# Two transformer layers with routed experts: results written back into 25 row buffers, and blank rows scattered beside the tokens' rows

## The chip, the cores and the metric

The kernel runs on one core of one Trainium2 chip. The metric is the device time of one execution in microseconds (us). Of the kernel before there are three timed runs: 940.62, 940.5 and 936.46 us, median 940.5. A further execution was taken with the profiler; all rows below are from it.

## The reference, cut to what matters

The input is 2048 tokens (4 sequences of 512) of 256 float32 values. There are two layers, and each adds an attention branch and an expert branch, both of the same normalised tokens, to the stream:

```python
xn = _layernorm(x, axis=-1)
x = x + _L0_attn_ref(xn, ...) + _L0_ffn_ref(xn, ...)   # linear attention; 32 experts, 8 per token, and a shared one
xn = _layernorm(x, axis=-1)
x = x + _L1_attn_ref(xn, ...) + _L1_ffn_ref(xn, ...)   # gated recurrence; 8 experts, 2 per token, and a shared one
```

The expert branch of the first layer, where the change lies:

```python
combine = _route(x, router_weight, e_bias)       # (2048, 32): weights of the 8 chosen experts, zero elsewhere
def body(acc, ws):
    wg, wu, wd, cw = ws
    h = jax.nn.silu(x @ wg.T) * (x @ wu.T)       # 256 -> 176
    return (acc + cw[:, None] * (h @ wd.T), None)
acc, _ = jax.lax.scan(body, jnp.zeros_like(x), (Wg, Wu, Wd, combine.T))
shared = jax.nn.silu(x @ sWg.T) * (x @ sWu.T) @ sWd.T
return (acc + shared).reshape(orig)
```

## The kernel before

**Blocks of rows.** Only the chosen pairs of token and expert are computed. The rows of a token (256 values, 32 weights and a row number, 289 words) are sorted by expert into a table in DRAM, `xg[0]`, so that each block of 128 rows belongs to one expert. With 16,384 pairs and up to 31 half-filled blocks there are 159 blocks in the first layer (NB0) and 39 in the second. VectorE computes the sorted place of each pair (`place`, L1394). GpSimd (POOL) then writes the rows with 128 indirect scatters (`scatter_rows`, L604), 8 passes of 16; pass n holds each token's n-th lowest expert, so low experts are complete early.

**Blank rows.** The unused rows at the end of an expert's last block must hold zeros and a row number beyond the tokens. SP blanks the 31 blocks that may lie behind all rows (L504). For the rest POOL scatters, before the first pass, 4 x 128 blank chunks of 8 rows over the end of each expert's last block (L617 to L623), waits until they have landed, and only then scatters rows over some of them. The index of a chunk comes from three VectorE instructions in `place` (L1407 to L1412).

**The path of a block.** SP loads block g into one of 14 buffers of `xb` (RING, `block_rows`, L469). TensorE (PE) turns it (L896), multiplies by the expert's gate and up weights (L905), turns the hidden tile (L922) and multiplies by the down weights (L931). ScalarE (ACT) copies what PE turned, applies silu, and copies the result into one of 13 buffers of `yb` (`block_result`, L1193). VectorE (DVE) weights the hidden tile (L1605). POOL adds the result rows in DRAM with an accumulating indirect DMA (`add_rows`, L608), to one of three sum buffers `accs` in turn; an add waits for the last one to the same buffer. Buffer g of `xb` holds the row numbers for the add, so SP loads block g + 14 only when add g has landed.

**What sets the order.** Each engine's program is a written list; semaphores order them. SP's list matters most here: after six row loads it issues, for g = 0, 1, 2 ..., the load of block g + 6 and then whatever else has been put at that g: down weights of eight experts at a time (`D_CHUNKS`, at g = 2 and 8, and one chunk before g = 0), and from g = 8 on the gate and up weights of one expert each (nine of them, the last of the 32). SP stops wherever a wait is not met, and what is behind it stops too. All its DMAs go through one queue. The rows of blocks below 32 (CAREFUL) wait only for as many passes as their expert needs.

**Ahead of the blocks.** Loads, norm, routing, placement; then PE computes the shared expert (16 tiles) and the linear attention while POOL scatters. SP waits for the blank scatters before it fills the sum buffers with zeros (16 DMAs, L506 to L511) and writes the blank rows of the second layer's table (5 DMAs, L512). The first add is issued behind the last scatter.

**After the blocks.** The three sums are loaded and added, and the second layer goes the same way with 39 blocks and two sum buffers, its recurrence interleaved with the blocks on PE.

Of the kernel before, what the change touches and what calls it, by code (L numbers as in the profile page):

```python
# [7 lines left out]
F32 = mybir.dt.float32  # L8
# [37 lines left out]
RING, AHEAD = 14, 6  # L46
# [8 lines left out]
YB_RING = 13  # L55
# [10 lines left out]
D_CHUNKS = (0, 8), (8, 16), (16, 24), (24, E0)  # L66
D_CHUNK_AT = {2: 2, 8: 3}
LATE_EXPERT_AT = 8
# [27 lines left out]
C_NAT0 = C_SUB + 1  # L96
# [21 lines left out]
EARLY_ADDS, ADD_EVERY = 1, 16  # L118
# [14 lines left out]
def build(nc, x_nat, w_attn, sh_gu0, sh_dn0, wgu0, wdn0, vecs, rows, consts, wgu1, wdn1, sh_gu1, sh_dn1, w_kq,  # L133
          w_og, out):
    with ExitStack() as ctx:
# [28 lines left out]
        BUF_AT = RING_AT + 16192  # L164
        BESIDE_AT = BUF_AT + 6144
        SMALL_AT = BESIDE_AT + 14080

# [11 lines left out]
        yb = buf("yb", [P, YB_RING, D])  # L179
# [16 lines left out]
        blank_idx = small("blank_idx", [P, ENDS], U32)  # L196
        table = small("table", [1, COLS0], I32)
# [10 lines left out]
        blank = region(BUF_AT, BESIDE_AT)  # L208
# [6 lines left out]
        end_of = early("end_of", [P, ENDS, P // CHUNKS])  # L215
        end_sum = early("end_sum", [P, ENDS])
# [29 lines left out]
        before_rows = region(RING_AT, BUF_AT)  # L246
# [29 lines left out]
        gates_a = region(RING_AT, BUF_AT)("gates_a", [P, GATES_RING, SHARED])  # L276
# [27 lines left out]
        xg = [nc.dram_tensor(f"xg{n}", (blocks * P, ROW), F32).ap() for n, blocks in enumerate((NB0, NB1))]  # L304
        accs = [nc.dram_tensor(f"accs{a}", (ROWS, D), F32).ap() for a in range(ACCS0 + ACCS1)]

        x_in = [sem(f"x_in{c}") for c in range(NBLK)]
# [16 lines left out]
        sums_early = [sem(f"sums_early{q}") for q in range(NBLK)]  # L324
# [6 lines left out]
        fin_in = [sem(f"fin_in{q}") for q in range(NBLK)]  # L331
# [119 lines left out]
        def _(sp):  # L451
            def tokens_in(c):
                sp.dma_start(acc[:, 4 * c:4 * c + 4, :], x_nat[blk(c), :].rearrange("(p j) d -> p j d", j=4))\
                    .then_inc(x_in[c], 16)
# [14 lines left out]
            def block_rows(g):  # L469
# [17 lines left out]
            def blank_blocks(n, low, high):  # L487
                for at in range(low * CHUNKS, high * CHUNKS, P):
                    many = min(P, high * CHUNKS - at)
                    sp.dma_start(chunks_of(n)[at:at + many, :], blank_rows[0:many].rearrange("p r w -> p (r w)"))\  # L490
                        .then_inc(xg_blank[n], 16)
# [14 lines left out]
            sp.wait_ge(ends_blank, 16 * ENDS)  # L506
# [25 lines left out]
            for g in range(NB0):  # L532
# [14 lines left out]
                if 0 <= g - CLOSED_AT < 2 * NBLK and (g - CLOSED_AT) % 2 == 0:  # L547
# [4 lines left out]
                    rows_by_chunk(acc, accs[0], slice(4 * q, 4 * q + 4), sums_early[q])  # L552
# [18 lines left out]
            for q in range(NBLK):  # L571
                rows_by_chunk(fin_b, accs[ACCS0 + 1], slice(4 * q, 4 * q + 4), fin_in[q])
# [10 lines left out]
        def _(pool):  # L583
# [6 lines left out]
            v.tensor_copy(tok_id, cst[:, C_NAT0:C_NAT0 + NT]).then_inc(ids_made, 1)  # L590
            v.memset(ones[:], 1.0)
# [25 lines left out]
            pool.wait_ge(ids_made, 3)  # L617
# [1318 lines left out]
```

## Time and profile before

The profiled execution took 940.82 us. Its span, from the first to the last instruction, is 939.0 us; the rest lies around it.

| engine | busy us | share of the span |
|---|---|---|
| PE (TensorE matmul) | 825.0 | 88% |
| POOL (GpSimd) | 490.2 | 52% |
| DVE (VectorE) | 357.8 | 38% |
| ACT (ScalarE) | 315.1 | 34% |

On the chain of waits that ended last PE has 61%, POOL 15%, DMA 9%. The largest groups are PE's L916 (20%) and L940 (15%), then POOL's scatters L605 (13%) and the adds (DMA, 5%).

| stage | us from the span's start |
|---|---|
| norm, routing, placement | 0 to 70 |
| scatters on POOL | 76.8 to 241.8 |
| shared expert and attention on PE | 71.5 to 213.6 |
| 159 blocks of the first layer on PE | 218.6 to 636.0 |
| sums, norm, second layer's shared part | 636 to 765 |
| 39 blocks and recurrence | 765 to 926 |
| last sums and store | 926 to 939 |

How to read a row of a timeline: start, duration, engine, line, operation, tile written <- tiles read, count. In brackets stands how long the engine was idle before it and who released it. PEclk and the granted clock are shares of full speed: 1.00 is TensorE's upper level, 0.50 the lower.

### The profile page before, as it was taken

Reading aid. Unit: us, or ns where it says so; the run is one execution under the profiler, and the core shown is the slowest. Engines: PE = TensorE matmul, PEld = TensorE weight load, DVE = VectorE, ACT = ScalarE, POOL = GpSimd, SP = SyncE. Lnnn points to the kernel's source line nnn. Section 1 sums busy time; section 2 is a strip of 40 time slices with the busy share of each in tenths; the row PEclk is TensorE's granted clock in tenths of the full one; section 3 lists DMA queues with packets and bytes.
Section 4 is the critical chain, followed back from the end, with each engine's and each line's share of the span. In section 5 each row is a group of like instructions: output and inputs, shape, how many; then the busy total and the mean of one; then the engine's idle time right before and its main releaser. Section 6 shows DMA issues by size and latency. Waiting matters only on the chain.

```text
span 939.0 us, 14771 instructions
## 1 busy us (share of the span) xinstructions
PE 825.0 (88%) x3722; PEld 577.6 (62%) x3722; DVE 357.8 (38%) x1065; ACT 315.1 (34%) x846; POOL 490.2 (52%) x383
## 2 busy tenths in 40 slices
PE   2969997977699999999999999990598989999993
PEld 2726764664466666666666666660455766777772
DVE  4552226662122323323233232333445623233446
ACT  4321221112133333333333333330641133344542
POOL 4115777777537766666666656652204726433330
PEclk9999998998899999999999999995799999999997
DMA  9429998378798866666766678668401336533335
GB/s 365 185 104 373 386 321 305 114 242 237 208 225 171 143 118 110 116 112 109 118 110 114 115 182 157 105 147 252 136 0 64 114 115 102 96 64 52 41 105 190
DMA packets 76908, 148.45 MB, mean 158 GB/s; under 512 B 10375, under 2 KB 61191, under 8 KB 73991
## 3 DMA queue, kind: packets, MB, share of 16 engines
q0 software_dynamic: 36768, 54.39, 31.2%
q1 hardware_dynamic: 39487, 91.03, 30.5%
q10 hardware_dynamic: 576, 2.10, 0.7%
q8 instruction: 38, 0.62, 0.3%
q14 instruction: 39, 0.32, 0.1%
HBM read 69.51 MB, written 77.96 MB: 157 GB/s over the span
## 4 chain that ended last, share of the span: by engine, by line
PE 61%; POOL 15%; DMA 9%; issue 7%; DVE 5%; ACT 2%; SPq 0%; ACTq 0%; DVEq 0%; POOLq 0%
PE banks L916 20%; PE banks L940 15%; POOL xg L605 13%; DMA accs<-yb,xb 5%; PE banks L901 4%; PE banks L927 4%; PE banks L690 2%; PE banks L758 2%; DMA xb<-xg 2%; PE banks L783 2%; PE banks L738 2%; POOL accs L613 2%; PE banks L678 1%; PE banks L984 1%; PE banks L1052 1%
## 5 line engine op out<-in xcount | busy, mean ns | idle before, releaser
L613 POOL DMA_INDIRECT accs<-yb,xb x198 | 308.8, 1560 | 254.5 <-ACT yb L1199 193.4
L916 PE MATMUL banks<-wgu,xt 128*128 x636 | 235.4, 466 | 0.3 <-ACT xt L1185 0.3
L1610 DVE SCALAR_TENSOR_TENSOR hid<-sg,xb,banks 128x176 f32<-128x176 f32 x198 | 78.7, 398 | 358.6 <-ACT sg L1191 358.6
L605 POOL DMA_INDIRECT xg<-tok,slot_int x160 | 157.9, 987 | 99.5 <-issue 50.3
L940 PE MATMUL banks<-wd,ht 88*128 x636 | 183.5, 382 | 1.2 <-DVE ht L1603 1.2
L1185 ACT COPY xt<-banks 128x256 f32<-128x256 f32 x198 | 73.7, 372 | 245.9 <-PE banks L901 245.9
L901 PE MATMUL banks<-cst,xb 128*128 128x128 f32 x396 | 108.8, 277 | 16.9 <-DMA xb<-xg 15.4
L940 PEld LDWEIGHTS banks<-wd,ht 88*128 88x128 f32 x636 | 97.3, 193 | 41.8 <-issue 26.9
L916 PEld LDWEIGHTS banks<-wgu,xt 128*128 128x128 f32 x636 | 97.7, 193 | 40.3 <-issue 25.8
L927 PE MATMUL banks<-cst,hid 128*88 128x128 f32 x396 | 108.0, 274 | 0.0
L1199 ACT COPY yb<-banks 128x256 f32<-128x256 f32 x198 | 73.7, 372 | 84.2 <-PE banks L940 81.6
L901 PEld LDWEIGHTS banks<-cst,xb 128*128 128x128 f32 x396 | 56.2, 143 | 60.9 <-DMA xb<-xg 18.4
L1603 DVE COPY ht<-banks 88x256 f32<-88x256 f32 x198 | 83.3, 420 | 9.3 <-PE banks L927 9.3
L1191 ACT ACTIVATE sg<-banks 128x176 f32<-128x176 f32 x198 | 64.0, 323 | 2.6 <-PE banks L916 2.5
L916 PE MATMUL banks<-gu,xt 128*128 x156 | 56.8, 462 | 0.4 <-ACT xt L1185 0.4
L927 PEld LDWEIGHTS banks<-cst,hid 128*88 128x88 f32 x396 | 48.3, 122 | 11.9 <-DVE hid L1610 0.4
L669 PE MATMUL banks<-cst,tok 128*128 128x128 f32 x64 | 13.7, 387 | 42.6 <-ACT tok L1097 37.6
L758 PE MATMUL banks<-shd,sh_t 128*128 128x256 f32 x192 | 48.0, 387 | 1.1 <-ACT sh_t L1123 1.1
L940 PE MATMUL banks<-dn,ht 88*128 x156 | 44.7, 381 | 1.0 <-DVE ht L1603 0.8
L738 PE MATMUL banks<-shw,xn 128*128 128x352 f32 x128 | 45.3, 478 | 0.0
L758 PEld LDWEIGHTS banks<-shd,sh_t 128*128 128x128 f32 x192 | 37.4, 196 | 12.2 <-ACT sh_t L1123 1.6
L669 PEld LDWEIGHTS banks<-cst,tok 128*128 128x128 f32 x64 | 11.3, 205 | 44.7 <-ACT tok L1097 32.4
(216 smaller groups left out, 866.6 us busy)
## 6 DMA issues: line engine op xcount, KB each, us to landing
xb<-xg SPq DMA_DIRECT2D x198, 144.5 KB, 2.9
accs<-zeros SPq DMA_DIRECT2D x16, 544.0 KB, 10.6
xg<-blank_rows SPq DMA_DIRECT2D x7, 1156.0 KB, 17.9
wd<-in_wdn SPq DMA_DIRECT2D x4, 1408.0 KB
wgu<-in_wgu SPq DMA_DIRECT2D x1, 5280.0 KB, 18.6
accs<-yb,xb POOLq DMA_INDIRECT x198, 3.8
wgu<-in_wgu SPq DMA_DIRECT2D x9, 352.0 KB, 5.5
wgu<-in_wgu SPq DMA_DIRECT2D x1, 2816.0 KB, 26.5
```

The lines of the kernel that those rows point to most:

```text
L605: pool.indirect_dma_start(xg[n], bass.IndirectOffsetOnAxis(ap=(slot_int1 if n else slot_int)[:, t, k:k + 1], axis=0), tokw[:, t, :], None) ...
L613: pool.indirect_dma_start(accs[a], bass.IndirectOffsetOnAxis(ap=xb[:, g % RING, ROW_ID:ROW].bitcast(U32), axis=0), yb[:, g % YB_RING, :], ...
L738: mm = pe.matmul(bank[2 * (t % 2) + 1][:, 0:SHARED], xn[:, k, t % NT * P:(t % NT + 1) * P], w[:, k, :], start=k == 0, stop=k == 1)
L758: mm = pe.matmul(bank[5 + t % 2][:, 0:D], sh_t[:, t % 2, c, :], w[:, c, :], start=c == 0, stop=c == SC - 1, skip_group_check=True)
L901: mm = pe.transpose(bank[4][:, k * P:(k + 1) * P], rows_of(g)[:, k * P:(k + 1) * P], eye)
L916: mm = pe.matmul(bank[2 + g % 2][:, 0:2 * F0], xt[:, g % 2, k, :], w[:, bass.ds(expert[g], 1), k, :].rearrange("p a n -> p (a n)"), start= ...
L927: mm = pe.transpose(bank[6][0:FH, c * P:(c + 1) * P], hb_[:, g % 2, c * FH:(c + 1) * FH], eye)
L940: mm = pe.matmul(bank[7][:, 0:D], ht[:, g % 2, c, :], w, start=c == 0, stop=c == 1, skip_group_check=True)
L1185: v.copy(xt[:, g % 2].rearrange("p k n -> p (k n)"), bank[4][:, 0:D]).then_inc(xt_done, 1)
L1199: v.copy(yb[:, g % YB_RING, :], bank[7][:, 0:D]).then_inc(y_done, 1)
L1603: v.tensor_copy(ht[:, g % 2].rearrange("p c n -> p (c n)"), bank[6][0:FH, 0:D]).then_inc(ht_done, 1)
L1610: v.scalar_tensor_tensor(out=hb_[:, g % 2, :], in0=sg[:, g % 2, :], scalar=weight, in1=bank[2 + g % 2][:, F0:2 * F0], op0=ALU.mult, op1=AL ...
```

## The change

- The ring of row buffers has 25 places in place of 14. `yb` is gone: ACT copies a block's result over the first 256 words of its own row buffer, and the add reads it from there. ACT's waits for a free result buffer and for the zero fills are gone.
- Down weights come in one chunk of eight experts (as before) and six of four, the first of these before g = 0, the others at g = 2, 5, 8, 11 and 14. The nine late experts start at g = 10.
- Placement runs behind the last two routing steps. A new function, `find_ends`, computes for each expert which chunks of 8 blank rows hold no row of a token, and which rows of the one shared chunk are blank. The index of anything else points to spare rows behind the table. So blanks and token rows are never written to the same place, and need no order.
- POOL starts with the scatters. The four blank scatters stand behind pass 0, two scatters of single blank rows (`pad_rows`) behind pass 1. All adds stand behind all scatters (one stood there before as well, behind the last scatter).
- SP does not wait for the blank scatters ahead of the zero fills. The second layer's blank rows come from a DRAM constant and are stored at g = 40.
- In the second layer the first load into a buffer that overlaps the shared expert's tiles waits until those are done. Some semaphores are shared, and memory is laid out anew.

```diff
-RING, AHEAD = 14, 6
+RING, AHEAD = 25, 6
-YB_RING = 13
-D_CHUNKS = (0, 8), (8, 16), (16, 24), (24, E0)
-D_CHUNK_AT = {2: 2, 8: 3}
-LATE_EXPERT_AT = 8
+D_CHUNKS = ((0, 8),) + tuple((low, low + 4) for low in range(8, E0, 4))
+D_CHUNK_AT = {2: 2, 5: 3, 8: 4, 11: 5, 14: 6}
+LATE_EXPERT_AT = 10
+BLANK1_AT = 40
...
+                if g == BESIDE_SLOT1:
+                    sp.wait_ge(sh_dn_mm, 2 * NT)
                 sp.dma_start(rows_of(g), xg[n][b * P:(b + 1) * P, :]).then_inc(xb_in[g % RING], 16)
...
             blank_blocks(0, FULL, NB0)
             experts_in(0)
-            sp.wait_ge(ends_blank, 16 * ENDS)
             for a in range(1, ACCS0 + ACCS1):
...
-            blank_blocks(1, 0, NB1)
             sp.wait_ge(filled, 16 * FILLED)
-            sp.wait_ge(xg_blank[1], 16 * BLANK_STORES[1])
+            sp.wait_ge(xg_blank[0], 16 * BLANK_STORES[0])
+            sp.wait_ge(ends_blank, 16 * (ENDS + 2))
...
+                if g == BLANK1_AT:
+                    blank_blocks(1, 0, NB1)
...
                 pool.indirect_dma_start(accs[a], bass.IndirectOffsetOnAxis(
-                    ap=xb[:, g % RING, ROW_ID:ROW].bitcast(U32), axis=0), yb[:, g % YB_RING, :], None, compute_op=ALU.add)\
+                    ap=xb[:, g % RING, ROW_ID:ROW].bitcast(U32), axis=0), rows_of(g)[:, 0:D], None, compute_op=ALU.add)\
                     .then_inc(added_to[a], 16)
...
-            pool.wait_ge(ends_found, 1)
-            for i in range(ENDS):
-                pool.indirect_dma_start(chunks_of(0), bass.IndirectOffsetOnAxis(ap=blank_idx[:, i:i + 1], axis=0),
-                                        blank_rows[:].rearrange("p r w -> p (r w)"), None).then_inc(ends_blank, 16)
-            pool.wait_ge(ends_blank, 16 * ENDS)
             pool.wait_ge(w_done, 2)
             pool.wait_ge(placed, 1)
             for n in range(TOPK0):
                 if n >= 2:
                     pool.wait_ge(passes[n % 2], PASS * (n // 2))
-                if n == TOPK0 - 1:
-                    pool.wait_ge(filled, 16 * FILLED)
-                    pool.wait_ge(acc_st, 16 * BATCH)
                 for t in range(NT):
                     scatter_rows(0, t, TOPK0 - 1 - n, passes[n % 2])
-                    if n == TOPK0 - 1 and t % ADD_EVERY == ADD_EVERY - 1 and t // ADD_EVERY < EARLY_ADDS:
-                        add_rows(t // ADD_EVERY)
-            for g in range(EARLY_ADDS, NB0):
+                if n == 0:
+                    pool.wait_ge(ends_found, 2)
+                    for i in range(ENDS):
+                        pool.indirect_dma_start(chunks_of(0), bass.IndirectOffsetOnAxis(
+                            ap=blank_idx[:, i:i + 1], axis=0), blank_rows[:].rearrange("p r w -> p (r w)"), None)\
+                            .then_inc(ends_blank, 16)
+                if n == 1:
+                    pool.wait_ge(ends_blank, 16 * ENDS)
+                    for i in range(2):
+                        pool.indirect_dma_start(xg[0], bass.IndirectOffsetOnAxis(ap=pad_idx[:, i:i + 1], axis=0),
+                                                pad_rows[:, i, :], None).then_inc(ends_blank, 16)
+            pool.wait_ge(filled, 16 * FILLED)
+            pool.wait_ge(acc_st, 16 * BATCH)
+            for g in range(NB0):
...
             def block_result(g):
                 act.wait_ge(d_mm, g + 1)
-                if g == 0:
-                    act.wait_ge(filled, 16 * FILLED)
-                if g >= YB_RING:
-                    act.wait_ge(added_to[ACC_OF[g - YB_RING]], 16 * (adds_before(g - YB_RING) + 1))
-                v.copy(yb[:, g % YB_RING, :], bank[7][:, 0:D]).then_inc(y_done, 1)
+                v.copy(rows_of(g)[:, 0:D], bank[7][:, 0:D]).then_inc(y_done, 1)
...
+            def find_ends():
...
+                link(v.scalar_tensor_tensor(out=pads[:], in0=bases[:], scalar=-1.0, in1=bank[6][:, D:D + E0],
+                                            op0=ALU.add, op1=ALU.add))
+                for j, a in enumerate((ends, pads)):
+                    v.tensor_tensor(end_of[:, j].rearrange("p (i g) -> p i g", i=ENDS),
+                                    a[:].rearrange("p (i g) -> p i g", i=ENDS), sel, ALU.mult)
...
+                v.tensor_tensor(blank_idx[:], k, dump, ALU.add).then_inc(ends_found, 1)
+                v.tensor_tensor(pad_idx[:], r, dump8, ALU.add).then_inc(ends_found, 1)
...
             count_up(0)
-            place(0)
             route0(0, 5)
             route0(1, 5)
+            place(0)
+            dve.wait_ge(ids_made, 4)
+            find_ends()
             block_experts(0)
             shared_tiles(0, beside_tile0)
```

## Rows read from the trace of the kernel before

**Rows 1.** Busy time by stretch: start:end, length, busy us (count) per engine, clock, DMA share, GB/s.

```profile
98.00:136.00 38.00, 37.43 (x161) 27.53 (x160) 8.92 (x19) 9.26 (x20) 28.83 (x31) 1.00 0.98 356
...
218.60:273.50 54.90, 43.63 (x175) 28.39 (x176) 11.22 (x29) 15.47 (x45) 30.05 (x28) 0.88 0.85 222
273.50:636.00 362.50, 361.30 (x1735) 250.67 (x1733) 111.42 (x290) 138.92 (x432) 230.37 (x150) 1.00 0.73 131
```

**Rows 2.** Timeline of PE, 231 to 281 us: first turn of blocks 5, 6, 9, 15, 16, 19.

```profile
231.75 0.27 PE L901 MATMUL banks<-cst,xb 128*128 128x128 f32 x1
...
238.81 0.44 PE L901 MATMUL banks<-cst,xb 128*128 128x128 f32 x1 [4.40 <-DMA xb<-xg]
...
252.75 0.48 PE L901 MATMUL banks<-cst,xb 128*128 128x128 f32 x1 [4.55 <-DMA xb<-xg]
...
270.91 0.33 PE L901 MATMUL banks<-cst,xb 128*128 128x128 f32 x1 [1.40 <-DMA xb<-xg]
...
273.49 0.27 PE L901 MATMUL banks<-cst,xb 128*128 128x128 f32 x1
...
280.98 0.27 PE L901 MATMUL banks<-cst,xb 128*128 128x128 f32 x1
```

**Rows 3.** Timeline of SP's DMA issues, 221 to 255 us (xb: row loads, wd: down weights).

```profile
221.49 0.42 SPq L466 DMA_DIRECT2D wd<-in_wdn  x1
224.01 2.64 SPq L482 DMA_DIRECT2D xb<-xg  x3
226.69 0.53 SPq L466 DMA_DIRECT2D wd<-in_wdn  x1
227.27 5.15 SPq L482 DMA_DIRECT2D xb<-xg  x5
...
253.56 0.41 SPq L466 DMA_DIRECT2D wd<-in_wdn  x1
...
254.39 0.43 SPq L482 DMA_DIRECT2D xb<-xg  x1
```

**Rows 4.** Timeline of DVE, placement to the first shared product.

```profile
59.59 0.69 DVE L1403 TENSOR_TENSOR over<-banks,cst 128x512 f32<-128x512 f32 x1 [10.22 <-PE banks L705]
...
61.29 0.19 DVE L1409 TENSOR_TENSOR end_of<-ends,cst 128x32 f32<-128x32 f32 x1
...
61.88 0.19 DVE L1413 TENSOR_TENSOR bases<-ends,n_blocks 128x32 f32<-128x32 f32 x1
...
65.86 0.58 DVE L1378 TENSOR_TENSOR rep<-mask,score 128x256 f32<-128x256 f32 x1
...
70.21 0.38 DVE L1430 TENSOR_SCALAR is_end<-ends,cst 128x32 f32<-128x32 f32 x2
...
70.96 0.52 DVE L1460 TENSOR_TENSOR sh_h<-sh_s,banks 128x352 f32<-128x352 f32 x1
```

**Rows 5.** Timeline of PE: the first turn of the shared expert.

```profile
71.54 0.90 PE L747 MATMUL banks<-cst,sh_h 128*128 128x128 f32 x3 [8.36 <-DVE sh_h L1460]
```

**Rows 6.** Timeline of POOL: first two scatters (L605), and adds (L613).

```profile
76.82 0.96 POOL L605 DMA_INDIRECT xg<-tok,slot_int  x1 [9.01 <-DMA xg<-blank_rows,blank_idx]
78.09 0.97 POOL L605 DMA_INDIRECT xg<-tok,slot_int  x1 [0.31 <-issue]
...
241.84 1.61 POOL L613 DMA_INDIRECT accs<-yb,xb  x1 [0.30 <-issue]
...
253.85 1.55 POOL L613 DMA_INDIRECT accs<-yb,xb  x1 [6.66 <-DMA accs<-yb,xb]
...
281.42 1.55 POOL L613 DMA_INDIRECT accs<-yb,xb  x1 [0.30 <-issue]
283.28 1.55 POOL L613 DMA_INDIRECT accs<-yb,xb  x1 [0.30 <-issue]
```

**Rows 7.** DMA issues of 98 to 136 us: count, size of one, median us to landing.

```profile
xg<-blank_rows SPq DMA_DIRECT2D x4, 1156.0 KB, 21.6
xg<-blank_rows SPq DMA_DIRECT2D x1, 1011.5 KB, 32.4
```

More of the change, by code:

```diff
@@ L95 @@
 C_SUB = C_SEL + P // CHUNKS
-C_NAT0 = C_SUB + 1
+C_SEL8 = C_SUB + 1
+C_S8 = C_SEL8 + CHUNKS
+C_DUMP = C_S8 + 1
+C_DUMP8 = C_DUMP + ENDS
+C_NAT0 = C_DUMP8 + 2
 C_NAT1 = C_NAT0 + NT
@@ L117 @@
 CAREFUL, TOGETHER = 32, 2
-EARLY_ADDS, ADD_EVERY = 1, 16
+BESIDE_SLOT = 23
+BESIDE_SLOT1 = next(g for g in range(NB0, ALL_BLOCKS) if g % RING >= BESIDE_SLOT)
+BLANK1_AT = 40
 TABLE_AT = 2
@@ L196, in build @@
         blank_idx = small("blank_idx", [P, ENDS], U32)
+        pad_idx = small("pad_idx", [P, 2], U32)
         table = small("table", [1, COLS0], I32)
@@ L207, in build @@
         sh_t = beside("sh_t", [P, 2, SC, P])
-        blank = region(BUF_AT, BESIDE_AT)
+        blank = region(ZEROS_AT, BESIDE_AT)
         zeros = blank("zeros", [P, FILL // FILLS])
@@ L214, in build @@
         blank_rows = early("blank_rows", [P, CHUNK, ROW])
-        end_of = early("end_of", [P, ENDS, P // CHUNKS])
-        end_sum = early("end_sum", [P, ENDS])
+        pad_rows = early("pad_rows", [P, 2, ROW])
+        pads = early("pads", [P, E0])
+        end_of = early("end_of", [P, 2, E0])
+        end_of8 = early("end_of8", [P, 2, E0])
+        end_sum = early("end_sum", [P, 2, ENDS])
+        end_sum8 = early("end_sum8", [P, 2, 2])
+        chunk_of = early("chunk_of", [P, 2, ENDS])
+        row_of = early("row_of", [P, 3, 2])
         shw0 = early("shw0", [P, KD, 2 * SHARED])
@@ L303, in build @@
         e_col1 = lower("e_col1", [P, 1])
-        xg = [nc.dram_tensor(f"xg{n}", (blocks * P, ROW), F32).ap() for n, blocks in enumerate((NB0, NB1))]
+        xg = [nc.dram_tensor(f"xg{n}", (many, ROW), F32).ap()
+              for n, many in enumerate((NB0 * P + ENDS * P * CHUNK + 2 * P, NB1 * P))]
         accs = [nc.dram_tensor(f"accs{a}", (ROWS, D), F32).ap() for a in range(ACCS0 + ACCS1)]
-        x_in = [sem(f"x_in{c}") for c in range(NBLK)]
+        quarter_in = [sem(f"quarter_in{c}") for c in range(NBLK)]
         const_in = sem("const_in")
@@ L1421, in place @@
                 v.tensor_scalar(ints[:], tops[:, :, 0:k], -1.0, None, ALU.add).then_inc(placed, 1)
+            def find_ends():
+                eight = P // CHUNKS
+                sel = cst[:, C_SEL:C_SEL + eight].unsqueeze(1).to_broadcast([P, ENDS, eight])
+                sel8 = cst[:, C_SEL8:C_SEL8 + CHUNKS].unsqueeze(1).to_broadcast([P, 2, CHUNKS])
+                dump, dump8 = cst[:, C_DUMP:C_DUMP + ENDS], cst[:, C_DUMP8:C_DUMP8 + 2]
+                link(v.scalar_tensor_tensor(out=pads[:], in0=bases[:], scalar=-1.0, in1=bank[6][:, D:D + E0],
[3 more added lines that the diff above has]
+                                    a[:].rearrange("p (i g) -> p i g", i=ENDS), sel, ALU.mult)
+                    last = v.tensor_tensor(end_of8[:, j].rearrange("p (i g) -> p i g", i=2),
+                                           a[:].rearrange("p (i g) -> p i g", i=2), sel8, ALU.mult)
+                link(last)
+                v.tensor_reduce(end_sum[:], end_of[:].rearrange("p j (i g) -> p j i g", i=ENDS), AX_X, ALU.add)
+                link(v.tensor_reduce(end_sum8[:], end_of8[:].rearrange("p j (i g) -> p j i g", i=2), AX_X, ALU.add))
+                k, whole = chunk_of[:, 0], chunk_of[:, 1]
+                r, mine, left = row_of[:, 0], row_of[:, 1], row_of[:, 2]
+                v.tensor_scalar(k, end_sum[:, 0], float(CHUNKS), cst[:, C_SUB:C_SUB + 1], ALU.mult, ALU.add)
+                link(v.tensor_scalar(r, end_sum8[:, 1], cst[:, C_S8:C_S8 + 1], None, ALU.add))
+                v.scalar_tensor_tensor(out=whole, in0=k, scalar=float(CHUNK), in1=end_sum[:, 1], op0=ALU.mult,
+                                       op1=ALU.is_ge)
+                v.scalar_tensor_tensor(out=mine, in0=end_sum8[:, 0], scalar=float(P), in1=r, op0=ALU.mult,
+                                       op1=ALU.is_gt)
+                link(v.scalar_tensor_tensor(out=left, in0=end_sum8[:, 0], scalar=-float(P), in1=r, op0=ALU.mult,
+                                            op1=ALU.add))
+                v.tensor_scalar(pad_rows[:, :, ROW_ID].bitcast(U32), left, float(T + P), None, ALU.add)
+                v.tensor_tensor(k, k, dump, ALU.subtract)
+                link(v.tensor_tensor(r, r, dump8, ALU.subtract))
+                v.tensor_tensor(k, k, whole, ALU.mult)
+                link(v.tensor_tensor(r, r, mine, ALU.mult))
+                v.tensor_tensor(blank_idx[:], k, dump, ALU.add).then_inc(ends_found, 1)
+                v.tensor_tensor(pad_idx[:], r, dump8, ALU.add).then_inc(ends_found, 1)
@@ L1858, in _constants @@
     c[:, C_SUB] = p % CHUNKS - CHUNKS
+    c[:, C_SEL8:C_SEL8 + CHUNKS] = np.arange(CHUNKS)[None] == p[:, None] // CHUNK
+    c[:, C_S8] = p % CHUNK
+    c[:, C_DUMP:C_DUMP + ENDS] = NB0 * CHUNKS + p[:, None] + P * np.arange(ENDS)
+    c[:, C_DUMP8:C_DUMP8 + 2] = NB0 * P + ENDS * P * CHUNK + p[:, None] + P * np.arange(2)
     tile = np.arange(NT)[None]
@@ L1862, in _constants, with _blank_chunks @@
     return c
+def _blank_chunks():
+    rows = np.zeros((P, CHUNK, ROW), np.float32)
+    pad = T + np.arange(P)[:, None] % CHUNKS * CHUNK + np.arange(CHUNK)
+    rows[:, :, ROW_ID] = pad.astype(np.uint32).view(np.float32)
+    return rows.reshape(P, CHUNK * ROW)
 def _by_place(a):
```

44 lines of the change are left out of this document (19 added, 25 removed).

## The prediction

> **What bounds the kernel now.** I read the busy time by stage first, then TensorE's timeline where the first layer's blocks begin, then SP's and POOL's timelines of that stretch, last the stretch in which the scatters are prepared. By stage: from 273.5 to 636.0 us PE is busy for 361.30 of 362.50 us, and from 218.6 to 273.5 for 43.63 of 54.90 at a granted clock of 0.88 [rows 1]. So the long block phase is PE's own, and only its first 55 us have room in them. A block takes (280.98 - 273.49) / 3 = 2.497 us there [rows 2]. Block 5 is turned at 231.75, so block 15 is due at 231.75 + 10 x 2.497 = 256.7; it comes at 270.91 [rows 2]. 14.2 us are lost: 4.40 + 4.55 + 1.40 = 10.35 in waits for a row load (blocks 6, 9 and 15, counting two turns to a block), and 3.9 in the slower clock behind them (the turn takes 0.44 and 0.48 us there and 0.27 elsewhere: the lower of the two levels).
>
> Why the row loads were late is in SP's timeline. Block 6 was issued in the run at 224.01, block 9 at 227.27, and they landed 14 and 25 us later. Both are below the ring's 14 buffers, so no add was awaited. Each stood in SP's queue behind a 1408 KB chunk of down weights, issued at 221.49 and 226.69 [rows 3]. Only block 15 was also held by the ring, since its buffer came free with add 1; it then waited behind the chunk of 253.56, from 254.39 to 270.9. So the early bound is the load queue, with the ring behind it.
>
> **The change part by part.** The sum is made against the profiled execution's 940.82 us (span 939.0 and 1.8 around it), 0.3 above the median of 940.5.
>
> *Start of the blocks.* VectorE stands idle for 10.22 us before placement begins at 59.59 [rows 4]. The two weight steps (65.86 to 70.21, 4.35 us) move into that idle time and cost nothing while it exceeds 4.35. Placement loses three instructions (61.29 to 61.88, 0.59 us) and ends at about 65.3. The new search for ends and pads has 19 instructions; at the 0.20 us of those three, 3.8 us (at 0.15 to 0.23: 2.9 to 4.4). The expert column takes 0.75 as before (70.21 to 70.96). The first shared product on VectorE then starts at 65.3 + 3.8 + 0.75 = 69.8, not 70.96, and PE, which waits 8.36 us for it [rows 5], goes on 1.2 us earlier (0.6 to 2.1). Everything from there to the first block is a chain of PE, ACT and VectorE that the change leaves alone, so all of it moves by 1.2.
>
> *Scatters.* The first can start at about 66.2 in place of 76.82, 10.6 us sooner, because it no longer waits until blanks have landed [rows 6]. Four blank scatters and two pad scatters now stand between the passes: 6 x 1.27 = 7.6 us (78.09 - 76.82 is one step). The first add comes at 241.84 - 10.6 + 7.6 = 238.8, 3 us sooner. It is off PE's path: with 25 buffers block 25 is the first to need an add. If the ring were still 14, 3 us would be all that this gives.
>
> *Zero fills and tail blanks.* The fills no longer wait for the blank scatters and go out ahead of 60 us, in a stretch where DMA moves little. SP has no other work until 135. Worth nothing for PE, either way.
>
> *Result buffers.* The copy of a result has the same shape, and ACT loses waits that held nothing long. Nothing.
>
> *Row loads.* This is the term that counts. SP no longer stops at block 14, and sends 25 row loads, six chunks of 704 KB (not three of 1408) and nine single experts of 352 KB in one run. Prices: between the landings of blocks 6 and 9 lie one chunk and three row loads, 252.75 - 238.81 = 13.9 us; less 3 x 0.5 a chunk is 12.4, half a chunk 6.2. For a row load of 144.5 KB and an expert of 352 KB there are two bounds. At the best rate of a full queue, 356 GB/s [rows 1], they take 0.4 and 1.0 us. At the rate of the late stretch itself (1408 + 434 KB in 13.9 us, 132 KB per us) they take 1.1 and 2.7. I take 0.5 and 1.2, near the low end: both loads have 128 rows, as those behind the fast row have, and a chunk has 88.
>
> PE's due times, moved by 1.2: block 9 240.5, block 15 255.5, block 18 263.0, block 21 270.5, block 24 278.0. Arrivals: block 9 has the same bytes ahead of it as block 6 had, and three rows more, 238.8 - 1.2 + 1.5 = 239.1, in time. Block 15 has what block 9 had and six rows more: 252.75 - 1.2 + 3.0 = 254.6, in time by 0.9. Block 18: half a chunk, two experts and three rows more, 254.6 + 6.2 + 2.4 + 1.5 = 264.7, late by 1.7. Block 21: half a chunk, three experts, three rows, 276.0, late by 3.8 after the 1.7. Block 24: three experts and three rows, 281.1, due at 283.5 by then. So 5.5 us of waits stay, and about 1 us of slow clock behind the longer one (3.9 / 3 each, above). Block 24 is turned at 278.0 + 5.5 + 1 = 284.5. Before it came at 270.91 + 9 x 2.497 = 293.4. The gain is 8.9 us.
>
> *Adds.* Three are in flight, one to each sum buffer. The first three took 253.85 - 241.84 = 12.0 us together; at 281 they are 1.86 us apart [rows 6], faster than PE's 2.497. At 12 us for three, add k lands at about 250 + 4.0k, and block 25 + k is due at 287 + 2.5k; with 6 us for the load and for turning two blocks ahead, (37 - 6) / 1.5 gives some 20 adds of slack.
>
> *Blank rows of the second layer.* Five stores, 4 x 1156 + 1011.5 KB, went out at about 100 us and the last took 32.4 us to land [rows 7]. They now stand behind the load of block 46, which waits for add 21 (4.0 apart to about 282, add 8, then 1.86: about 305 us). PE is then at block 32; the load of block 47, behind the stores, is due 37 us later. The cover is 37 against 32.4 us, and what exceeds it would be paid one for one. I take nothing; the bounds are 0 and some 5 us.
>
> *After 300 us* nothing in PE's order is altered: the second layer's loads come after the same waits, and its blocks already ran without a stall.
>
> Sum: 940.8 - 8.9 = 931.9; forecast **932 us**.
>
> **Rivals.**
> *No wait stays.* With 0.4 for a row and 1.0 for an expert block 21 is late by about 3; if the chunk is cheaper too, because scatters end 3 us earlier, none is. Gain 293.4 - 278.0 = 15.4: 925.4. For it: blocks 9 and 15 come out in time by my own prices. Against it: six chunks still carry the same bytes, and the nine experts move ahead to join them.
>
> *The queue stays the limit.* With 0.8 and 1.8 (the middle between the bounds) block 15 is late by 0.9, block 18 by 5, block 21 by 12; block 24 comes near 292, gain 1 to 2: 936 to 940. For it: DMA engines were 0.85 busy in the stretch [rows 1]. Against it: that share includes scatters, which end sooner.
> The Trainium skill, DMA: Bandwidth & Descriptors, section on why a DMA increments its semaphore by 16, says that a copy runs on the largest number of engines, up to 16, that divides its slowest dimension. By that an 88-row chunk has 11 of 16, in halves as in wholes, so halving would shorten no engine's share of the queue. The 0.85 while PE waited for loads agrees with engines left idle beside full ones. The same page's rules for kernel authors want 1 MiB or more per DMA, which 704 KB is below, and its fit puts about 2.0 us of fixed time on each; by that, three more DMAs would cost up to 6 us, an estimate, if nothing overlapped. SP's three row loads went out within 2.64 us [rows 3], so fixed parts can overlap.
>
> *Slower: the adds become the bound.* A row buffer now stays taken until its add has landed. If the burst of loads, and then the blank stores, keep three adds at 12 us (4.0 each against 2.497), PE runs into the ring. The slack of some 20 adds is used up at about 330 us; add 21 lands at 334, and with the blank stores behind it the pace would hold until 366. PE would lose 1.5 us on each of nine adds, 14 us: about 946. It decides from the point where adds are still 4 us apart at 330. Against it: 1.86 at 281 to 283, in the middle of the same expert loads.
>
> **How the numbers follow.** Forecast (two short waits stay, 928 to 935) 0.45; no wait stays (924 to 928) 0.25; the queue stays the limit (935 to 940) 0.21; slower 0.07; something else 0.02. About 0.5%, 4.7 us, is what a measurement of this kernel can tell from no change. Faster by more than that (below 936.1): 0.45 + 0.25 and a small part of the third, 0.74. Within it: 0.19. Slower: 0.07. The range from 924.5 to 939 leaves out the slowest case, the top of the third and the edge of the second, not quite 0.2.
>
> **What would show it.** On PE's timeline: no wait at blocks 6 and 9, waits of 1 to 4 us near blocks 18 and 21, block 24 near 284.5. First add near 239; VectorE's first shared product near 69.8. None of the 32 us of blank stores visible on PE near 305 to 345. I am wrong if the waits for row loads still sum to 10 us between 218 and 290, if PE waits for rows between 300 and 380, or if the stage from 300 to the end is not as long as before.

## The result, and the profile after

The changed kernel takes 928.14 us (median of 4 runs, 926.95 to 932.23) beside 939.63 for the kernel before: a ratio of 0.9882 [0.9853, 0.9912]. In a later job on one chip it was 929.34 beside 937.72, 0.9910 [0.9870, 0.9950]. Every ratio is taken over undisturbed runs, which leaves out one run of e5 below, at 933.70 us. The forecast was 932.

The profiled execution took 928.9 us, span 927.1: 11.9 less than before. First the busy time by stretch in the changed kernel (columns as in [rows 1]).

```profile
98.00:136.00 38.00, 37.43 (x158) 27.02 (x157) 9.57 (x21) 8.43 (x18) 28.86 (x31) 1.00 0.48 163
218.25:273.36 55.11, 52.15 (x235) 35.19 (x235) 14.99 (x39) 20.31 (x60) 31.05 (x27) 0.94 0.98 262
273.36:623.54 350.18, 348.98 (x1674) 241.96 (x1674) 107.51 (x279) 134.32 (x417) 228.13 (x149) 1.00 0.77 144
```

Against [rows 1] the gain is all in the second line. PE is busy for 52.15 of the first 55 us of the blocks, where it was busy for 43.63, while the DMA engines are 0.98 busy in place of 0.85 and move 262 GB/s in place of 222. Behind that, PE idles for 1.20 us in 350, as before (362.50 - 361.30). The first line shows the blank stores gone from 98 to 136 us: DMA share 0.48 for 0.98, at no cost or gain to PE.

PE's timeline, changed kernel: the first turn of the shared expert, of blocks 0, 5, 21 and 24, and the first product behind the sums.

```profile
68.92 0.90 PE L767 MATMUL banks<-cst,sh_h 128*128 128x128 f32 x3 [6.07 <-DVE sh_h L1503]
...
218.25 0.69 PE L921 MATMUL banks<-cst,xb 128*128 128x128 f32 x2 [5.92 <-DMA xb<-xg]
...
231.17 0.27 PE L921 MATMUL banks<-cst,xb 128*128 128x128 f32 x1
...
273.36 0.33 PE L921 MATMUL banks<-cst,xb 128*128 128x128 f32 x1 [2.07 <-DMA xb<-xg]
...
280.93 0.27 PE L921 MATMUL banks<-cst,xb 128*128 128x128 f32 x1
...
646.22 1.97 PE L689 MATMUL banks<-cst,tok 128*128 128x128 f32 x8 [22.68 <-ACT tok L1117]
```

The waits at blocks 6, 9 and 15 [rows 2] are gone. One is left, 2.07 us at block 21. From block 0 to the end of the last down product 405.3 us pass in place of 417.4.

The ledger of these two executions, in us: block 0 comes 0.4 earlier; the block stage is 12.1 shorter; from its end to the first product behind the sums 22.7 pass in place of 26.3, 3.6 less; and from there to PE's last product 268.1 in place of 264.0, 4.1 more. 0.4 + 12.1 + 3.6 - 4.1 = 12.0. The prediction had 1.2 for the first term, 7.7 for the second (its 8.9 less that 1.2) and nothing for the last two, so the first, third and fourth had to be told from chance.

### The profile page after: what moved, and what is told of

It reads as the page before. It is cut to its first block, busy times and chain, and to the rows that moved or that the text cites. A ratio compares the mean times of both kernels' runs of the same rounds, so it can differ in the third digit from the quotient of the medians.

```text
span 927.1 us, 14608 instructions
## 1 busy us (share of the span) xinstructions
PE 826.2 (89%) x3722; PEld 579.6 (63%) x3722; DVE 359.3 (39%) x1081; ACT 315.4 (34%) x846; POOL 493.0 (53%) x386
## 4 chain that ended last, share of the span: by engine, by line
PE 68%; POOL 12%; DVE 5%; issue 5%; DMA 5%; ACT 2%; SPq 2%; DVEq 0%; ACTq 0%; POOLq 0%
PE banks L936 23%; PE banks L960 17%; POOL xg L622 12%; PE banks L921 4%; PE banks L947 4%; DMA xb<-xg 3%; PE banks L710 2%; PE banks L778 2%; PE banks L758 2%; PE banks L803 2%; PE banks L698 2%; PE banks L1004 1%; PE banks L1072 1%; PE banks L1076 1%; PE banks L1050 1%
## 5 line engine op out<-in xcount | busy, mean ns | idle before, releaser
L630 POOL DMA_INDIRECT accs<-xb x198 | 309.0, 1560 | 244.4 <-ACT xb L1215 157.9
L1215 ACT COPY xb<-banks 128x256 f32<-128x256 f32 x198 | 73.9, 373 | 82.5 <-PE banks L960 82.5
L689 PEld LDWEIGHTS banks<-cst,tok 128*128 128x128 f32 x64 | 11.3, 205 | 41.2 <-ACT tok L1117 28.8
## 6 DMA issues: line engine op xcount, KB each, us to landing
xg<-in_blank SPq DMA_DIRECT2D x4, 1156.0 KB, 11.9
```

The costliest lines, as they stand in the source:

```text
L630: pool.indirect_dma_start(accs[a], bass.IndirectOffsetOnAxis(ap=xb[:, g % RING, ROW_ID:ROW].bitcast(U32), axis=0), rows_of(g)[:, 0:D], Non ...
L1215: v.copy(rows_of(g)[:, 0:D], bank[7][:, 0:D]).then_inc(y_done, 1)
```

## The experiments

**Which part made the gain.** Theory A: the load queue alone made the old waits, so the halved chunks are the change that counts. Theory B: the number of row buffers is. Four kernels undo one part, the other, both, or do one alone. e1 (whole chunks):

```diff
-D_CHUNKS = ((0, 8),) + tuple((low, low + 4) for low in range(8, E0, 4))
-D_CHUNK_AT = {2: 2, 5: 3, 8: 4, 11: 5, 14: 6}
+D_CHUNKS = (0, 8), (8, 16), (16, 24), (24, E0)
+D_CHUNK_AT = {2: 2, 8: 3}
```

> The changed kernel, with the down weights of layer 1 again in four chunks of 8 experts, loaded at blocks 2 and 8 (25 row buffers, no ring, adds after all scatters: unchanged). In this kernel's profile blocks 6, 9, 15 and 18 begin without a wait and only block 21 waits for its rows (2.07 us). Theory A (the load queue alone made the old waits: a 1.4 MB chunk and 1.0 MB of weights stand ahead of the row loads): the waits at blocks 6 and 9 come back at about 4 us each, the wait at block 21 may go, since fewer loads stand ahead of it; block 24 at 286 to 289 instead of 280.9, the time 934 to 937. Theory B (the ring of 14 buffers made them): nothing changes at blocks 6 and 9, block 24 stays at 281 and the time at 928.

e2 (ring of 14):

```diff
-RING, AHEAD = 25, 6
+RING, AHEAD = 14, 6
-BESIDE_SLOT1 = next(g for g in range(NB0, ALL_BLOCKS) if g % RING >= BESIDE_SLOT)
+BESIDE_SLOT1 = NB0 + 14
```

> The changed kernel with 14 row buffers in place of 25, so that the rows of block g wait for the add of block g - 14 (the chunks of 4 experts stay). Theory A (load queue): no wait at blocks 6 and 9 (their buffers are fresh, as in the kernel before); but an add is the last user of a buffer now, the first add is at 239 and the ninth at 264, so the load of block 14's rows, issued six blocks ahead, stands behind the first add, and SP with it: first long wait between blocks 14 and 20, time 930 to 936. Theory B (the number of buffers is what the gain comes from): 936 to 940, with waits already at blocks 6 and 9.

e3 is both edits:

> The changed kernel with both undone: 14 row buffers and four chunks of 8 experts. Results still go into the row buffers and the adds still follow all scatters. Theory A (load queue): near the run with whole chunks, a few us above it if the adds release the buffers late: 936 to 942. Theory B (ring): the same as the run with 14 buffers. If the parts add, this run's time less the changed kernel's is the sum of the two single differences; if one wait covers the other, it is less.

e8 is the kernel before with the changed kernel's `D_CHUNKS`, `D_CHUNK_AT` and `LATE_EXPERT_AT`, and nothing else of the change:

> The kernel before with one part of the change alone: the down weights in chunks of 4 experts at blocks 2, 5, 8, 11, 14 and the late experts from block 10. The result ring, 14 row buffers, blanking beside the scatters and the order of the adds stay as before. Theory A (load queue): this alone takes the waits of 1.9, 2.0 and 1.4 us at blocks 6, 9 and 15 away (4.40, 4.55 less the pitch, 1.40), block 24 near 284 to 287 instead of 293.5, time 930 to 934. Theory B (ring): still 937 to 940.

Measured, with the kernel before at 937.75 us: e1 934.47, ratio 0.9961 [0.9928, 0.9994]; e2 935.69, 0.9970 [0.9935, 1.0005]; e3 939.78, 1.0038 [1.0009, 1.0066]; e8 937.10, 0.9994 [0.9966, 1.0021]. Beside the kernel before, each is worth 0 to 4 us or costs 2. But e1, e2 and e3 also hold the rest of the change (blank rows beside the scatters, no `yb`, all adds behind all scatters), so the two parts are read against e3, which has neither. In shares of the kernel before, the buffers then take away 0.8% (e1), the chunks 0.7% (e2), and both together 1.6 or 1.3% (the changed kernel's two jobs), each good to about 0.4%. By time the parts add, as far as the runs can tell, which is the test written down for e3.

So neither theory holds in full. Theory A's times came true in e1, e2 and e3, and so did its waits at blocks 6 and 9 in e1 and none there in e2. But the buffers are worth as much as the chunks there, and in e8 theory A had 930 to 934 and theory B 937 to 940. Theory B failed in e1 and e2. The timelines show where SP and PE wait. PE in e1, the turns that waited:

```profile
237.20 0.33 PE L921 MATMUL banks<-cst,xb 128*128 128x128 f32 x1 [1.82 <-DMA xb<-xg]
...
251.46 0.48 PE L921 MATMUL banks<-cst,xb 128*128 128x128 f32 x1 [6.14 <-DMA xb<-xg]
```

These are blocks 6 and 9: with 25 buffers but whole chunks the two waits of [rows 2] are back, and only block 15's stays away. It stays away in e3 too, with 14 buffers, so its absence is not shown to be the buffers' work. Now e8, PE's waiting turns:

```profile
265.29 0.33 PE L901 MATMUL banks<-cst,xb 128*128 128x128 f32 x1 [0.81 <-DMA xb<-xg]
...
268.71 0.33 PE L901 MATMUL banks<-cst,xb 128*128 128x128 f32 x1 [0.68 <-DMA xb<-xg]
...
278.33 0.48 PE L901 MATMUL banks<-cst,xb 128*128 128x128 f32 x1 [4.20 <-DMA xb<-xg]
```

Blocks 6, 9 and 15 are in time here, and the waits have moved to blocks 18, 19 and 21. SP's issues in e8 and POOL's adds in e8, the same 20 us:

```profile
255.72 0.32 SPq L482 DMA_DIRECT2D xb<-xg  x1
...
265.14 0.33 SPq L482 DMA_DIRECT2D xb<-xg  x1
265.51 0.41 SPq L466 DMA_DIRECT2D wd<-in_wdn  x1
265.97 0.33 SPq L462 DMA_DIRECT2D wgu<-in_wgu  x1
267.69 0.33 SPq L482 DMA_DIRECT2D xb<-xg  x1
...
276.26 0.33 SPq L482 DMA_DIRECT2D xb<-xg  x1
```

```profile
256.68 1.56 POOL L613 DMA_INDIRECT accs<-yb,xb  x1 [2.97 <-ACT yb L1199]
...
265.80 1.55 POOL L613 DMA_INDIRECT accs<-yb,xb  x1 [3.52 <-DMA accs<-yb,xb]
...
277.21 1.55 POOL L613 DMA_INDIRECT accs<-yb,xb  x1 [5.41 <-DMA accs<-yb,xb]
```

With 14 buffers the landing of an add releases both the next add to its sum and a row load, and all that is queued behind that row load: these three adds start 0.7 to 1.0 us after an SP issue, and the last two had waited for an add to land (the first is put down to ACT). So the chunk behind row 20 goes out at 265.51 and block 21's rows at 267.69. In the changed kernel they go out at 250.49 and 251.47:

```profile
226.16 2.68 SPq L497 DMA_DIRECT2D xb<-xg  x3
...
233.86 2.27 SPq L497 DMA_DIRECT2D xb<-xg  x2
...
243.71 0.33 SPq L497 DMA_DIRECT2D xb<-xg  x1
...
250.49 0.41 SPq L479 DMA_DIRECT2D wd<-in_wdn  x1
...
251.47 3.04 SPq L497 DMA_DIRECT2D xb<-xg  x1
```

These are the row loads of blocks 9, 15, 18 and 21 (the first of each line) and the chunk ahead of the last. Block 21's rows land 21.8 us after their issue here and 10.6 us after it in e8, so the queue is still long where the ring does not hold SP.

e2 stops in the same way: SP needs 15.40 us for three row loads from 226.94, and PE waits 1.79 and 4.26 us at blocks 18 and 21. So with the chunks halved it is the ring that stops SP in e8 and e2, and with 25 buffers but whole chunks it is the queue that delays the rows in e1. This table gives each profiled execution (turn of block 0; from there to the end of the last down product; from there to the first product behind the sums; from there to PE's last product; the row-load waits over 0.4 us behind block 1).

| kernel | median us | block 0 | block stage | sums | rest | waits at blocks (us) |
|---|---|---|---|---|---|---|
| before | 937.7 | 218.6 | 417.4 | 26.3 | 264.0 | 6, 9, 15 (4.40, 4.55, 1.40) |
| e8, before with the chunks | 937.1 | 219.1 | 411.6 | 25.0 | 268.8 | 18, 19, 21 (0.81, 0.68, 4.20) |
| e3, both undone | 939.8 | 217.7 | 414.3 | 24.4 | 267.8 | 6, 9 (2.45, 4.93) |
| e1, whole chunks | 934.5 | 219.7 | 414.4 | 25.3 | 264.2 | 6, 9 (1.82, 6.14) |
| e2, ring of 14 | 935.7 | 213.9 | 412.6 | 26.2 | 267.5 | 18, 21, 47 (1.79, 4.26, 0.52) |
| changed | 928.1 | 218.3 | 405.3 | 22.7 | 268.1 | 21 (2.07) |
| changed, again | 929.3 | 216.1 | 403.6 | 24.8 | 267.9 | none |
| e4, rows early | 926.0 | 213.1 | 410.6 | 24.3 | 264.5 | 12, 18, 21 (1.09, 0.85, 3.42) |
| e5, ends late | 926.4 | 215.3 | 404.2 | 24.7 | 264.5 | 21 (0.90) |
| e6, weights spread | 927.9 | 217.8 | 403.8 | 24.0 | 268.6 | none |
| e7, e4 to e6 together | 913.1 | 208.8 | 401.3 | 23.4 | 264.5 | 9 (0.50) |
| e11, e7 with 12 rows | 913.4 | 209.9 | 400.6 | 23.1 | 268.3 | none |

Beside the kernel before, the block stage is 3.0 shorter in e1, 5.9 in e8, and 12.1 and 13.8 in the changed kernel. Beside e3 it is no shorter in e1, 1.7 in e2, and 9.0 and 10.7 in the changed kernel. So by the block stage the whole is more than its parts, and by time it isn't. One profile stands for each kernel, and they are not all typical: e1's is the slowest of its ten runs, 3.8 us above their median, and that of the kernel before took 940.82 us, 3.1 above the median of 31 runs in this job. Nor do the timed runs of e8 (at most 0.34% faster) bear out its 5.9, or those of e3, 2 us above the kernel before, its 3.1. How the gain splits, and whether the two parts help each other, isn't settled. What is shown is that the waits move, and that the halved chunks, worth 0.6 us on the kernel before, are worth some 4 to 7 us beside the rest of the change (e3 to e2, e1 to the changed kernel). Why they are worth so little in e8 isn't shown; its row-load waits still sum to 5.7 us beside 10.35 before.

**What of the ledger is chance, and what else holds PE.** The second job ran the changed kernel again beside three edits, on one chip.

> The changed kernel as it is, on the same chip as the three runs beside it, as their yardstick; it was 928.1 with a ratio to the kernel before of 0.9882 [0.9853, 0.9912]. If the gain is the change's own, the ratio falls within 0.985 to 0.992 again, and in the trace blocks 6, 9, 15 and 18 begin without a wait and the last down product ends within 1 us of 405 us behind the first block's turn. If the first profile was lucky in its order of transfers, waits turn up at other blocks and the block stage takes 408 us and more.

It was 929.34 us, ratio 0.9910, and its block stage is 403.6 us without one wait. So the 2.07 us at block 21 belong to that execution, and not to every execution of the kernel.

e4 (rows early) moves the first six row loads ahead of the attention's stores:

```diff
+            for g in range(AHEAD):
+                block_rows(g)
             for b in range(BATCH):
                 sp.wait_ge(attn_added, 4 * b + 4)
...
-            for g in range(AHEAD):
-                block_rows(g)
...
                     if g >= 2:
                         pe.wait_ge(hid_done, g - 1)
+                    if g == 0:
+                        pe.wait_ge(attn_added, 4 * BATCH)
```

> The changed kernel with the first six blocks' row loads issued ahead of the stores of the attention sum (and the first up product made to wait for the last of the attention's adds, which the stores did until now). Theory (TensorE stands 5.92 us ahead of the first block because its rows are asked for only when the last attention sum is stored): the wait at the first block goes from 5.92 to under 2 us, every later block comes 4 to 5 us earlier while the row loads keep up, and the time falls by 4 to 5 us against the changed kernel's on the same chip. Rival (the row loads are the limit of the first 21 blocks whenever they begin, since the weights of layer 1 share the engines): the waits only move behind the first block, to blocks 6 to 21, and the time stays within 2 us.

925.96 us, 0.9865 [0.9823, 0.9906]; 3.4 below the changed kernel, with intervals that overlap. Block 0 starts with no wait at 213.07, but the row loads lose what was won. PE in e4, the first and the longest of the new waits, and its busy time from 265 to 275 us:

```profile
242.74 0.33 PE L921 MATMUL banks<-cst,xb 128*128 128x128 f32 x1 [1.09 <-DMA xb<-xg]
...
270.62 0.48 PE L921 MATMUL banks<-cst,xb 128*128 128x128 f32 x1 [3.42 <-DMA xb<-xg]
```

```profile
265.00:275.00 10.00, 6.58 (x23) 4.13 (x22) 1.52 (x4) 1.93 (x6) 4.64 (x3) 0.74 0.99 272
```

With DMA at 0.99, PE is busy for 6.58 of 10 us at a granted clock of 0.74: the wait of 3.42 us at block 21, and the lower level behind it. The rival came true in part.

e5 (ends late) moves `find_ends` behind the first shared product on DVE:

```diff
+                if t == 0:
+                    dve.wait_ge(ids_made, 4)
+                    find_ends()
...
-            dve.wait_ge(ids_made, 4)
-            find_ends()
```

> The changed kernel with the list of row ends worked out on VectorE beside the first shared tile in place of ahead of it (19 instructions, 2.65 us in the trace). Theory (what VectorE does ahead of sh_h stands on TensorE's path): the wait before the first shared turn goes from 6.07 to about 3.4 us, the first block's turn comes 2 to 2.6 us earlier, the time falls by 2 to 2.6. Rival (the lead is lost before the blocks, as 2.2 of the change's 2.6 us were between the first shared turn and the first block): the first block at 217.5 to 218.5, the time within 1 us.

PE in e5:

```profile
66.76 0.44 PE L767 MATMUL banks<-cst,sh_h 128*128 128x128 f32 x2 [3.43 <-DVE sh_h L1503]
```

The wait is 2.64 us shorter, as the theory has it; block 0 comes at 215.3 beside 216.1. The time, 926.44 us or 0.9867 [0.9791, 0.9942], cannot tell 2.6 us.

e6 (weights spread) is

```diff
-D_CHUNK_AT = {2: 2, 5: 3, 8: 4, 11: 5, 14: 6}
-LATE_EXPERT_AT = 10
+D_CHUNK_AT = {2: 2, 6: 3, 10: 4, 14: 5, 18: 6}
+LATE_EXPERT_AT = 13
```

> The changed kernel with the down weights' chunks at blocks 2, 6, 10, 14 and 18 in place of 2, 5, 8, 11 and 14, and the late experts from block 13 in place of 10. Theory (the one wait that is left, 2.07 us at block 21, is the queue of these loads, which come faster than the engines carry them): block 21 begins without a wait, block 24 at 278 to 279 instead of 280.9, the time falls by 2. Rival (the bytes have to come by then whatever their order): the wait moves to a block between 21 and 26, the time within 1 us; if a late weight load itself comes too late, TensorE waits on wd or wgu at blocks 16 to 28 and the time rises.

927.86 us, 0.9887 [0.9847, 0.9927], block stage 403.8: no difference that the runs can tell, since the kernel beside it had no wait to lose. What it bought is slack: block 21's rows, issued at 243.44, land 19.6 us later, 8.0 us ahead of the block's turn at 271.00. In the changed kernel's second profile they land 0.4 us ahead.

**The three together.** e7 is e4, e5 and e6 in one kernel. e11 has 12 row loads ahead too (`AHEAD = 12`, with `D_CHUNK_AT = {1: 2, 4: 3, 8: 4, 12: 5, 16: 6}`, `LATE_EXPERT_AT = 6`, `BLANK1_AT = 34`). The text on record names block 15 for e4's wait; counted from block 0 in its timeline it is block 21.

> The changed kernel with the three edits of the last job together: six row loads ahead of the attention's stores, the row ends worked out beside the first shared tile, and the weights of layer 1 spread out (chunks at blocks 2, 6, 10, 14, 18, late experts from block 13). Measured alone: 925.96, 926.44 and 927.86 us, the changed kernel 929.34 beside them. Theory A (the starts add up, and the spread weights take away the 3.42 us wait that came back at block 15 when the blocks began earlier): first block at 210 to 211, block stage 404 to 406 us, time 919 to 922. Theory B (with the blocks 5 us earlier the engines cannot bring rows and weights in time, whatever their order): block stage 408 to 412, time 924 to 927.

> As the run beside it, but 12 row loads ahead of the attention's stores in place of 6, so that 0.87 MB more are moved while DMA is half busy (0.53 to 0.63 between 205 and 215 us). The row load of block g + 12 is issued where that of g + 6 was; the weights keep their places among the rows (chunks behind rows 13, 16, 20, 24, 28, late experts behind rows 18 to 26). Theory A (the queue of 220 to 275 us is the limit once the blocks begin earlier, about 250 GB/s in this stretch): 0.87 MB less in it are 3.5 us, so no wait over 1 us stays, block stage 404 us, time 918 to 921 and not above the run with 6. Theory B (12 row loads at 190 to 205 us hold up the attention's stores or the scatters): the last attention sum's store and block 12 come later, time at or above that of the run with 6.

e7 took 913.11 us, 0.9712 [0.9680, 0.9745], and e11 913.37, 0.9707 [0.9669, 0.9745]. Both are 15 to 18 us below the changed kernel (the latter by the ratios), and theory A's 919 to 922 was too high. Of the 14.4 us between the profiled executions of e7 (912.43) and of the changed kernel's second job (926.86), 7.3 are at block 0 and 2.3 in the block stage. The other 4.8 lie in the sums and the rest, which no edit touched. For e11, at 916.33, it is 6.2 and 3.0, and 1.3 in those two. PE's first block turns in e7, then its busy time by stretch:

```profile
208.76 0.38 PE L921 MATMUL banks<-cst,xb 128*128 128x128 f32 x2
209.69 0.41 PE L921 MATMUL banks<-cst,xb 128*128 128x128 f32 x2 [0.55 <-ACT xt L1207]
211.80 0.27 PE L921 MATMUL banks<-cst,xb 128*128 128x128 f32 x1
```

```profile
208.76:273.36 64.60, 63.12 (x300) 42.96 (x300) 19.28 (x50) 25.11 (x75) 40.48 (x36) 1.00 0.93 265
273.36:610.09 336.73, 335.53 (x1611) 232.77 (x1610) 103.72 (x269) 129.35 (x402) 226.77 (x147) 1.00 0.77 145
```

The clock is 1.00 from block 0 on, and block 2 turns 3.0 us behind block 0. In the changed kernel's second profile that took 5.2 us (216.08 to 221.29), at the lower level. This is 2.2 of the 2.3 us by which e7's block stage is below 403.6, and it was in no expectation. e4's 3.42 us wait at block 21 is gone: its rows land 6.0 us ahead of the turn at 260.00. The spread weights are the likely cause, as in e6 by itself, since e5's edit only makes the blocks earlier; no run has e4 and e5 without e6. Moving 12 rows early instead of 6 gave nothing more in time.

## Why the prediction was right or wrong

**Start of the blocks.** Mis-sized at its source, then lost on the way. DVE in the changed kernel, from placement to the first shared product:

```profile
59.26 0.69 DVE L1419 TENSOR_TENSOR over<-banks,cst 128x512 f32<-128x512 f32 x1 [5.42 <-PE banks L725]
...
64.95 0.18 DVE L1438 SCALAR_TENSOR_TENSOR pads<-bases,banks 128x32 f32<-128x32 f32 x1
...
67.60 0.38 DVE L1473 TENSOR_SCALAR is_end<-ends,cst 128x32 f32<-128x32 f32 x2
...
68.34 0.52 DVE L1503 TENSOR_TENSOR sh_h<-sh_s,banks 128x352 f32<-128x352 f32 x1
```

The weight steps did go into the idle time (10.22 [rows 4] to 5.42). The search took 67.60 - 64.95 = 2.65 us and not 3.8: its starts lie 0.07 to 0.26 us apart, and the short steps are mostly those where an instruction doesn't read what the one before it wrote. PE's wait fell from 8.36 to 6.07, by 2.3 and not 1.2, in each of the seven profiles that keep the order. "All of it moves by 1.2" failed: of 2.6 us at the first shared turn, 0.4 were left at block 0. PE's last out products of the attention, 2.93 us earlier, took 5.41 us in place of 3.72, at a granted clock of 0.68 in place of 1.00, and the wait ahead of block 0 was 5.92 in place of 5.07. In the six profiles of kernels with the changed kernel's work ahead of block 0, it comes between 213.9 and 219.7 us, so this term is smaller than its scatter.

**Scatters, zero fills, result buffers.** Right. The first scatter is at 65.94 us (66.2 forecast), the first add at 238.95 (238.8).

**Row loads.** Right in kind and direction. Blocks 6, 9 and 15 were in time, as worked out. "5.5 us of waits stay, and about 1 us of slow clock" failed: block 18 was not late, block 21 by 2.07, 0 and 0.90 us in the changed kernel's two profiles and e5's. Block 24 came at 280.93, not 284.5. The rows of blocks 9, 15, 18 and 21 landed at 239.0, 252.1, 260.9 and 273.3 us, where the sum had 239.1, 254.6, 264.7 and 276.0. So the mis-sized term is the way from block 9 to block 21: 34.3 us, and 32.8 in the second profile, where the prices gave 36.9. The step from 9 to 15 (two half chunks and six rows) took 13.1 and not 15.5, that from 15 to 18 took 8.8 and not 10.1, and that from 18 to 21 was priced too low in the first profile (12.4, not 11.3) and too high in the second (10.5). The chunk's 12.4 us came from 238.8 to 252.8 us of the kernel before, where the last scatters and the first adds ran beside it; how each step divides among chunk, rows and experts isn't shown.

Block 24 came 12.5 us earlier than before, and 16.9 in the second profile, where 8.9 were forecast. By its block stage the kernel is nearer to the rival **No wait stays** (no wait at all in its second profile). That rival's 925.4 was not reached, in part for the reason under the last step, and so it is in part luck that the time came within 4 us of 932.

**The queue stays the limit** fell. The Trainium skill, DMA: Bandwidth & Descriptors, rules for kernel authors, asks for 1 MiB or more per DMA; six chunks of 704 KB in place of three of 1408 brought no wait to blocks 6, 9 and 15 in e8, so here the smaller loads cost nothing visible. The 2.0 us of fixed time that the prediction took from the same page of the Trainium skill is its fit to DMAs issued from GpSimd. These are issued by SP, and no run here shows such a cost for them. What held SP once chunks were halved, with 14 buffers, was the ring (e8, e2). "The early bound is the load queue, with the ring behind it" is the sentence that the experiments bear out best.

**Adds, and the blank stores.** Right, closer than it looks. The adds around the five stores in the changed kernel (POOL):

```profile
305.27 1.55 POOL L630 DMA_INDIRECT accs<-xb  x1 [0.30 <-issue]
319.45 1.55 POOL L630 DMA_INDIRECT accs<-xb  x1 [12.63 <-DMA accs<-xb]
325.42 1.55 POOL L630 DMA_INDIRECT accs<-xb  x1 [4.43 <-DMA accs<-xb]
```

The stores went out at 302.24 (305 forecast). An add behind them waited 12.63 us, and PE waited for none. The rival **the adds become the bound** had the stall, but not its length: two adds and not nine. In e2, where the stores went out at 317.37, PE waited 0.52 us for the rows of block 47 behind them, so there the cover was just used up.

**"After 300 us nothing in PE's order is altered"** is true of the order, and of the time only by luck. From block 24's turn to PE's last product 633.4 us pass in place of 632.9, because two differences cancel; in the second profile it is 635.8, so the stage behind was not as long as before. The sums took 22.7 to 26.3 us over the twelve profiles, and kernels with 14 and with 25 buffers overlap there, so the 3.6 us gained can't be credited to the change. The rest took 264.0 to 264.5 in five profiles and 267.5 to 268.8 in seven. The difference is two stretches. The changed kernel and e7, at the second layer's gates and at the last products (start:end, as above):

```profile
661.00:665.00 4.00, 3.38 (x6) 2.07 (x7) 0.17 (x1) 1.53 (x4) 0.00 (x0) 0.57 0.02 4
907.00:911.00 4.00, 4.00 (x11) 3.24 (x12) 0.98 (x1) 0.65 (x2) 0.00 (x0) 0.57 0.56 111
```

```profile
648.00:652.00 4.00, 3.63 (x12) 2.39 (x13) 0.33 (x2) 1.30 (x4) 0.00 (x0) 1.00 0.02 4
892.00:896.00 4.00, 3.57 (x17) 2.96 (x17) 1.25 (x3) 1.18 (x4) 0.00 (x0) 1.00 0.58 121
```

At 0.57 PE has 6 and 11 products in 4 us; e7, at 1.00 in the like place, 12 and 17. Followed product by product, the two stretches make up 2.0 and 1.5 of the 3.7 us between these two executions, and most of the 4.1 us lost in the ledger. The kernel before had neither stretch in its profile, so part of the gain was given back here, by chance as far as the runs show. What decides it isn't settled; the last section has what went before it.

## What to carry to other kernels

When a queue makes one wait and a ring of buffers the next, an edit to one can look worthless where it is tried first: the halved chunks gave 0.6 us on the kernel before and some 4 to 7 beside the rest of the change. So try such edits together, and undo each from the whole, before one is dropped. The early rows, the row ends moved and the spread weights (e4 to e6) are by their ratios 0.4, 0.4 and 0.2% below the changed kernel alone, all with intervals that overlap its, and 2.0% together. Of that the profiles put 9 to 10 us, 1.0%, in the stretch that was edited. That the three are worth more than their sum isn't shown by time, as the single intervals are too wide. Follow a buffer to its last user (here the add, not the turn), and ask what else is queued behind the instruction that waits for it. After such a change read the stage's own length over more than one profile; here the total has some 4 us in it that belong to no edit.

## What the runs showed of the hardware

The granted clock falls to the lower level at short pauses, but not at each. At the gates PE pauses 2.59 us, and the stretch behind ran at 0.57 in the changed kernel and at 1.00 in e7:

```profile
661.62 6.65 PE L710 MATMUL banks<-shw,xn 128*128 128x360 f32 x16 [2.59 <-ACT gates_a L1137]
```

```profile
648.37 5.08 PE L710 MATMUL banks<-shw,xn 128*128 128x360 f32 x16 [2.59 <-ACT gates_a L1139]
```

In all twelve profiles that stretch and the last one, some 245 us later, are either both slow or both not. One thing ahead of them differs: in the five profiles where neither is slow, the granted clock rose from 0.50 to 1.00 at 6.6 to 7.5 us behind the first product behind the sums, and in the other seven at 7.7 to 9.4 us. The Trainium skill, TensorE: Matmul & The Clock Gate, section on what's actually happening, says that the number of slow matmuls differs from run to run of one kernel, since the gate's timing doesn't begin with the kernel. No run here shows the cause.

An avoided wait gave back more than its length: e4's and e7's start without the 5.9 us pause ahead of block 0 also took away the slow first two blocks, 2.2 us.
